# Dense mixture: routing in four rounds of 8 tiles instead of two of 16, bias matrix cleared by DMA

**Profiler page.** One profiled execution on the slowest core, in us unless ns is written; L12 is line 12 of the kernel. 1 busy time (PEld: TensorE's weight loads), 2 busy tenths in 40 slices (PEclk: granted clock), 3 DMA queues, 4 the chain that ended last, 5 costly groups with the idle time before them and its releaser, 6 DMA issues. The chain is left out here.

```text
span 3760.6 us, 107741 instructions
## 1 busy us (share of the span) xinstructions
PE 2615.3 (70%) x40100; PEld 2212.0 (59%) x40101; DVE 2149.7 (57%) x5877; ACT 1147.8 (31%) x2653; POOL 1445.3 (38%) x1531
## 2 busy tenths in 40 slices
PE   5768842665666565566548688829977788878898
PEld 5657732555555555565437577728865666656686
DVE  5645544655666556666546555565445656655653
ACT  2335521222222222222014255512223333333221
POOL 3768753111111111111115768832324444444333
PEclk8879975666667666666558789959966878877799
DMA  8368881000000000000026378860000000000001
GB/s 286 127 153 146 137 196 31 3 3 4 3 4 3 4 3 4 4 3 3 3 95 211 129 150 149 132 169 1 1 24 1 0 0 0 0 0 0 25 1 45
DMA packets 195703, 211.86 MB, mean 56 GB/s; under 512 B 20891, under 2 KB 186651, under 8 KB 195267
## 3 DMA queue, kind: packets, MB, share of 16 engines
q1 hardware_dynamic: 141506, 130.25, 11.8%
q0 software_dynamic: 53760, 75.53, 11.1%
HBM read 95.06 MB, written 110.66 MB: 55 GB/s over the span
## 5 line engine op out<-in xcount | busy, mean ns | idle before, releaser
L409 POOL DMA_INDIRECT routed_sum<-s_ffn_staged,s_ffn_tokens x288 | 448.3, 1557 | 137.1 <-issue 65.6
L1924 POOL TENSOR_TENSOR s_attn_S_decayed<-s_attn_S,s_attn_chunk_decay 128x128 f32<-128x128 f32 x128 | 62.2, 486 | 858.7 <-DVE s_attn_S L2260 858.7
L400 POOL DMA_INDIRECT routed_rows<-s_ffn_rowbuf,s_ffn_index x256 | 258.3, 1009 | 129.1 <-issue 71.9
L967 DVE SCALAR_TENSOR_TENSOR x<-s_ffn_y_ps,s_ffn_combine,x 128x256 f32<-128x256 f32 x320 | 154.8, 484 | 183.6 <-PE s_ffn_y_ps L1063 180.4
L858 POOL TENSOR_TENSOR x<-x,s_ffn_part 128x256 f32<-128x256 f32 x192 | 141.5, 737 | 288.3 <-DVE x L1030 269.6
L1063 PE MATMUL s_ffn_y_ps<-s_ffn_w_hi,s_ffn_xT_hi 128*128 128x512 f32 x512 | 218.8, 427 | 0.0
L2390 PE MATMUL s_attn_bank<-s_attn_aq_mid,s_attn_w_mid 32*32 32x48 f32 x4096 | 96.0, 268 | 162.3 <-DVE s_attn_aq_mid L2190 76.9
L1063 PE MATMUL s_ffn_y_ps<-s_ffn_w_lo,s_ffn_xT_hi 128*128 128x512 f32 x512 | 206.2, 403 | 0.0
L1063 PE MATMUL s_ffn_y_ps<-s_ffn_w_hi,s_ffn_xT_lo 128*128 128x512 f32 x512 | 204.1, 399 | 0.0
L646 PE MATMUL s_ffn_bank<-s_ffn_gu_hi,s_ffn_xT_hi 128*128 x576 | 186.9, 324 | 14.7 <-DVE s_ffn_xT_lo L601 6.1
L2390 PEld LDWEIGHTS s_attn_bank<-s_attn_aq_mid,s_attn_w_mid 32*32 32x32 f32 x4096 | 83.7, 154 | 191.8 <-issue 191.6
(11 more groups left out here) (428 smaller groups left out, 8468.0 us busy)
## 6 DMA issues: line engine op xcount, KB each, us to landing
s_ffn_staged<-routed_rows SPq DMA_DIRECT2D x288, 144.0 KB
routed_sum<-s_ffn_blank SPq DMA_DIRECT2D x6, 4224.0 KB, 27.6
s_ffn_gu_hi<-routed_sum SPq DMA_DIRECT2D x8, 1024.0 KB, 12.0
s_ffn_gu_lo<-routed_sum SPq DMA_DIRECT2D x8, 1024.0 KB, 11.9
routed_rows<-s_ffn_pad SPq DMA_DIRECT2D x34, 144.0 KB, 1.8
routed_sum<-s_ffn_staged,s_ffn_tokens POOLq DMA_INDIRECT x288
x<-in_L_attn_x_dram SPq DMA_DIRECT2D x8, 512.0 KB, 7.5
s_ffn_staged<-n_L_ffn_expert_gate_dram SPq DMA_DIRECT2D x16, 256.0 KB, 4.4
```

Of the source, the lines that this page charges most:

```text
L400: nc.gpsimd.indirect_dma_start(rows_dram, bass.IndirectOffsetOnAxis(index[:, n, t, k:k + 1], 0), rowbuf[:, at + t, :], None).then_inc(scat ...
L409: nc.gpsimd.indirect_dma_start(accs[n % ACCS], bass.IndirectOffsetOnAxis(tokens[:, n:n + 1], 0), y[:, n % RING, :], None, compute_op=ALU.a ...
L967: nc.vector.scalar_tensor_tensor(x[:, t, :], y, combine[:, t, e:e + 1], x[:, t, :], ALU.mult, ALU.add).then_inc(weighed, 1)
```

**Starting point.**

| | before |
|---|---|
| median of 3 runs | 3764.73 us |
| the profiled execution | 3762.21 us, its span 3760.6 us |
| busy share of the span: PE, DVE, ACT, POOL | 70%, 57%, 31%, 38% |
| fourth stage: first VectorE operation, first product | at 2506.73, at 2538.69 us |
| last stage: first VectorE operation, first product | at 3497.08, at 3529.02 us |
| last stage: first weight converted for the split (start, duration) | 3503.21, 1.06 us |
| last stage: memset of the bias matrix on GpSimd (start, duration) | 3508.33, 3.51 us |
| last stage: first routing, first operation, start of the sum of exponentials | at 3529.26, at 3530.87 us |
| PE busy in 3497 to 3529, 3540 to 3596, 3596 to 3650 | 20.91 of 32, 55.94 of 56, 54.00 of 54 us |
| DVE busy in the same | 30.33, 28.86, 31.46 us |
| granted clock in the same | 0.54, 0.94, 1.00 |

**Reference program.**

```python
xn      = layernorm(x)                          # over 256
logits  = xn @ gate_w.T + gate_b                # 10 choices
prob    = softmax(logits)
combine = prob[:8] where among the top 2 of 10, divided by their sum, times 0.5
x       = x + sum_e combine[e] * (xn @ expert_w[e] + expert_b[e])   # 8 experts, all computed
```

**Modification.** The rounds of routing have 8 tiles instead of 16, so four pairs are prepared ahead of the loop and three rounds of four pairs inside it, on tiles 0 to 3, 8 to 11 and 16 to 19. The statistics of tiles 16 to 31 move into the loop, as do two calculations of 1 / deviation. The bias matrix is half as wide and is cleared by a DMA from a constant in DRAM instead of a GpSimd memset. The bias matmul reads 64 partitions instead of 128.

```diff
--- before.py
+++ after.py
@@ -765,10 +765,11 @@
     nc = g.nc
     ET, E, TOP, PAIR = 8, 10, 2, 2
     NU = ET // PAIR
-    HALF = tiles // 2
-    PAIRS, HALF_PAIRS = tiles // 2, tiles // 4
+    HALF = tiles // 4
+    ROUNDS = tiles // HALF
+    PAIRS, HALF_PAIRS = tiles // 2, HALF // 2
     W = 2 * D
-    LN_PARTS = ((0, 4), (4, 8), (8, HALF), (HALF, tiles))
+    LN_PARTS = ((0, 4), (4, 8), (8, 16), (16, 24), (24, tiles))
     VECTOR_OPS, SCALED = 6, 3
     PARTS = 3
     a = g.args
@@ -788,14 +789,14 @@
         top8 = st.sb("top8", [P, HALF, 8])
         total, n_above = st.sb("total", [P, HALF]), st.sb("n_above", [P, HALF])
         combine = st.sb("combine", [P, tiles, ET])
-        cT = st.sb("cT", [P, 2, P])
+        cT = st.sb("cT", [P, ROUNDS, P])
         xn, x32 = st.sb("xn", [P, 2, W]), st.sb("x32", [P, 2, W])
         xT_hi, xT_lo = (st.sb(f"xT_{p}", [P, PAIRS, W], F32R) for p in ("hi", "lo"))
         part = st.sb("part", [P, PARTS, SCALED, D])
         y_ps = [st.ps(f"y_ps{b}", [P, 512]) for b in range(4)]
         xT_ps = [st.ps(f"xT_ps{b}", [P, 512]) for b in range(2)]
         logit_ps, bias_ps = st.ps("logit_ps", [P, 512]), st.ps("bias_ps", [P, 512])
-        cT_ps = logit_ps[:, 512 - P:]
+        cT_ps = logit_ps[0:HALF * ET, 512 - P:]
 
         router_loaded, small_loaded = sem("router_loaded"), sem("small_loaded")
         bias_cleared, bias_loaded = sem("bias_cleared"), sem("bias_loaded")
@@ -822,7 +823,8 @@
                 for k in range(KC):
                     w = a["L1_ffn_expert_w"][u * PAIR:(u + 1) * PAIR, k * P:(k + 1) * P, :].rearrange("e p n -> p e n")
                     sp.dma_start(staged[:, u, k, :].rearrange("p (e n) -> p e n", n=D), w).then_inc(w_loaded[u], 16)
-            sp.wait_ge(bias_cleared, 1)
+            sp.dma_start(bias_rows[:], g.consts["zeros"].unsqueeze(1).broadcast_to([P, HALF, D])).then_inc(bias_cleared, 16)
+            sp.wait_ge(bias_cleared, 16)
             for t in range(HALF):
                 sp.dma_start(bias_rows[t * ET:(t + 1) * ET, t, :], a["L1_ffn_expert_b"]).then_inc(bias_loaded, 16)
             sp.wait_ge(bias_loaded, 16 * HALF)
@@ -843,13 +845,13 @@
 
             invert_deviation(0)
             invert_deviation(1)
-            invert_deviation(2)
-            nc.gpsimd.memset(bias_rows[:], 0.0).then_inc(bias_cleared, 1)
             for u in range(NU):
                 split_low(u)
-            invert_deviation(3)
+            invert_deviation(2)
 
             for t in range(tiles):
+                if t in (HALF // 2, HALF + HALF // 2):
+                    invert_deviation(3 + t // HALF)
                 pool.wait_ge(weighed, VECTOR_OPS * (t + 1))
                 for n in range(SCALED):
                     pool.wait_ge(evicted, SCALED * t + n + 1)
@@ -872,7 +874,7 @@
 
             def weights_out(h):
                 act.wait_ge(cT_done, h + 1)
-                nc.scalar.copy(cT[:, h, :], cT_ps).then_inc(cT_copied, 1)
+                nc.scalar.copy(cT[0:HALF * ET, h, :], cT_ps).then_inc(cT_copied, 1)
 
             for p in range(HALF_PAIRS):
                 copies(p)
@@ -891,10 +893,10 @@
                     at_least(act, gathered, SCALED * (t - PARTS + 1))
                     nc.scalar.mul(part[:, t % PARTS, u - 1, :], y_ps[u][:, D:2 * D],
                                   combine[:, t, 2 * u + 1:2 * u + 2]).then_inc(evicted, 1)
-                    if u == 1 and h == 0 and j < HALF_PAIRS:
-                        copies(HALF_PAIRS + j)
-                    if u == 1 and h == 0 and j == HALF_PAIRS + 1:
-                        exponentials(1)
+                    if u == 1 and h + 1 < ROUNDS and j < HALF_PAIRS:
+                        copies(HALF_PAIRS * (h + 1) + j)
+                    if u == 1 and h + 1 < ROUNDS and j == HALF_PAIRS:
+                        exponentials(h + 1)
 
         @block.vector
         def _(dve):
@@ -972,21 +974,17 @@
             measure(4, 5, 6, 7)
             normalise(0)
             normalise(1)
-            measure(8, 9, 10, 11)
+            chain(dve, nc.vector.memset(restart[:], 1.0))
+            chain(dve, nc.vector.memset(restart[:, :, 0:1], 0.0))
             x_low(0)
             normalise(2)
-            measure(12, 13, 14, 15)
+            measure(8, 9, 10)
             x_low(1)
             normalise(3)
-            for p in range(2, HALF_PAIRS):
-                x_low(p)
-                if p + 2 < HALF_PAIRS:
-                    normalise(p + 2)
-                if p < 6:
-                    measure(*range(8 + 4 * p, 12 + 4 * p))
-                if p == 6:
-                    chain(dve, nc.vector.memset(restart[:], 1.0))
-            chain(dve, nc.vector.memset(restart[:, :, 0:1], 0.0))
+            measure(11, 12, 13)
+            x_low(2)
+            measure(14, 15)
+            x_low(3)
             centre(0)
             normalise(HALF_PAIRS)
             probabilities(0)
@@ -998,9 +996,10 @@
 
             for t in range(tiles):
                 h, j = t // HALF, t % HALF
-                if t == HALF:
-                    dve.wait_ge(routed, 2)
+                if j == 0 and h > 0:
+                    dve.wait_ge(routed, h + 1)
                 n = 0
+                side = h + 1 < ROUNDS
                 for u in range(NU):
                     dve.wait_ge(y_done, t * NU + u + 1)
                     accumulate(t, n, y_ps[u][:, 0:D], 2 * u)
@@ -1008,23 +1007,28 @@
                     if u == 0:
                         accumulate(t, n, y_ps[u][:, D:2 * D], 1)
                         n += 1
-                        if h == 0 and j == HALF_PAIRS + 1:
-                            centre(1)
-                    if u == 1 and h == 0:
+                        if side and j == HALF_PAIRS:
+                            centre(h + 1)
+                    if u == 1 and side:
                         if j < HALF_PAIRS - 1:
-                            normalise(HALF_PAIRS + j + 1)
+                            normalise(HALF_PAIRS * (h + 1) + j + 1)
+                        if j == HALF_PAIRS + 1:
+                            probabilities(h + 1)
                         if j == HALF_PAIRS + 2:
-                            probabilities(1)
+                            compare()
                         if j == HALF_PAIRS + 3:
+                            weigh(h + 1)
+                            if h + 2 < ROUNDS:
+                                normalise(HALF_PAIRS * (h + 2))
+                    if u == 2 and side:
+                        if j == HALF_PAIRS + 1:
                             pick()
-                        if j == HALF_PAIRS + 4:
-                            compare()
-                        if j == HALF_PAIRS + 5:
+                        if j == HALF_PAIRS + 2:
                             settle_ties()
-                        if j == HALF_PAIRS + 6:
-                            weigh(1)
-                if h == 0 and j < HALF_PAIRS:
-                    x_low(HALF_PAIRS + j)
+                        if h < 2 and j < HALF_PAIRS:
+                            measure(16 + HALF * h + 2 * j, 17 + HALF * h + 2 * j)
+                if side and j < HALF_PAIRS:
+                    x_low(HALF_PAIRS * (h + 1) + j)
                 dve.wait_ge(bias_done, t + 1)
                 at_least(dve, weighed, t * VECTOR_OPS + n)
                 nc.vector.tensor_tensor(x[:, t, :], bias_ps[:, 0:D], x[:, t, :], ALU.add).then_inc(weighed, 1)
@@ -1075,7 +1079,7 @@
             pe.wait_ge(xlo_done, HALF_PAIRS)
             for t in range(tiles):
                 h, j = t // HALF, t % HALF
-                side = h == 0 and j < HALF_PAIRS
+                side = h + 1 < ROUNDS and j < HALF_PAIRS
                 for u in range(NU):
                     if t == 0:
                         pe.wait_ge(w_lo, u + 1)
@@ -1083,7 +1087,7 @@
                         pe.wait_ge(xlo_done, t // 2 + 1)
                     products(t, u)
                     if u == 0 and side:
-                        transposes(HALF_PAIRS + j)
+                        transposes(HALF_PAIRS * (h + 1) + j)
                 if j == 0:
                     pe.wait_ge(routed, h + 1)
                     nc.tensor.transpose(cT_ps, combine[:, h * HALF:(h + 1) * HALF, :].rearrange("p t e -> p (t e)"),
@@ -1091,9 +1095,9 @@
                     pe.wait_ge(cT_copied, h + 1)
                     pe.wait_ge(bias_loaded, 16 * HALF)
                 if side:
-                    logits(HALF_PAIRS + j)
+                    logits(HALF_PAIRS * (h + 1) + j)
                 at_least(pe, weighed, t * VECTOR_OPS)
-                nc.tensor.matmul(bias_ps[:, 0:D], cT[:, h, :], bias_rows[:, j, :], start=True, stop=True
+                nc.tensor.matmul(bias_ps[:, 0:D], cT[0:HALF * ET, h, :], bias_rows[0:HALF * ET, j, :], start=True, stop=True
                                  ).then_inc(bias_done, 1)
             pe.wait_ge(w_lo, NU)
 
@@ -2532,6 +2536,7 @@
         "identity": np.eye(P, dtype=np.float32),
```

(1 more changed line is left out.)

**After the run.** About level: a run takes 0.35% more time than it did.

The changed kernel took 3778.08 us (median of 8 runs, 3767.24 to 3786.18) against 3763.41 us for the kernel before (8 runs, 3758.44 to 3773.32). The ratio is 1.0035, 95% interval 1.0019 to 1.0051: 0.35% slower, about 13 us. Forecast were 15 us the other way.

What follows compares the result with a forecast made beforehand. Layer norm, transposes and routing bound the time ahead of the loop, TensorE in it. 14.4 - 5.3 - 1.6 = 7.5 us per stage, 15 for both: 3764.7 - 15 = 3749.7; predicted 3750 us, between 3742 and 3758.

Steps and rivals of the forecast that it cites:

- what the change adds on TensorE: In the loop: transposes and logits on 12 tiles instead of 8, 5.3 us, and two more hand-overs, 1.6 us, per stage.
- the gain ahead of the loop: Ahead of the last stage's loop: combine weights ready at 3523 in place of 3537.3, 14.4 us gained per stage.
- the last split: Ahead of the loop: GpSimd's splits start at 3504.3, catch one or two normalises, the last at about 3515.5.
- the queued normalise: Ahead of the loop: the normalise queued before the softmax follows the rstd of tiles 8 to 15 (3517.5), at 3518.2.
- the first tile's 24 products: Before the combine weights are ready: these products, about 9 us, fit inside the 14.4 us gained.
- carrying tiles: In the loop: four more tiles with transposes and logits, 7.37 us against 6.04 plain, cost 5.3 us a stage.
- the hand-overs: In the loop: two more hand-overs of combine weights cost 0.8 us each, 1.6 us in all per stage.
- VectorE's inserted work: In the loop: VectorE's measuring and routing fit in its idle half and should cost nothing.
- the clear by DMA: Bias matrix: the 1 MB clear is awaited only by the bias rows, needed late; the 3.51 us memset is removed.
- strongest rival: In the loop: statistics hold a PSUM bank, 1.5 us in 8 tiles, 12 us a stage, 3774; slower given 0.05.

**Why the prediction was wrong.**

The main cause of the measured 13 us loss is the bias matmul. With 8 tiles a round, 8 tiles x 8 experts fill 64 partitions instead of 128, and the diff cuts its operands to those 64. Each time TensorE goes from the 128-row products to this 64-row matmul and back, the weight load on either side no longer runs under the matmul ahead of it (gaps of 0.37 and 0.33 us in front of the two loads). That makes a plain tile 6.42 us instead of 6.03 and a carrying one, which also does the transposes and logits of two later tiles, 7.63 instead of 7.37: about 20 x 0.39 + 12 x 0.26 = 11 us a stage, 22 us in both.

Two opposite edits show it, each against runs of the kernel before measured with it. With the matmul over 128 partitions again, nothing else changed but the zeros that fill it, the kernel took 3746.29 us, 0.9961 of the kernel before (interval 0.9946 to 0.9976). With only the 64-partition form put into the kernel before, which leaves out the bias of every second group of 8 tiles, it took 3784.31 us, 1.0071 (1.0048 to 1.0094).

It is the change of form that costs, not a partition count under 128 or slow work inside: in one run each, 96 partitions gave 3750.49 us and a plain tile of 6.02 us, and a second 64-partition matmul behind the first added 0.41 us to a tile, no more than the 0.43 us of a 128-partition one. The Trainium skill, TensorE: Matmul & The Clock Gate, "Why this matters for your kernels", says that a single matmul over 32 partitions takes as long as one over 128. At 64 partitions the trace agrees for a matmul that has no change of form ahead of it (376 ns in the median for the second of the two, 379 for one over 128); what was lost lies in its neighbours.

**Failed: what the change adds on TensorE.** The prediction added transposes, logits and hand-overs, and took the bias matmul as unchanged; it never priced the operands cut to 64 partitions, which the diff shows. The missing term is about 22 us by the tile steps. Between the kernels with and without the form the two mixture stages differ by 18.8 us in the traces of the changed kernel and by 21.3 in those of the kernel before. The times say more: 1.0035 - 0.9961 is 28 us and 1.0071 is 27 us, each uncertain by 8 to 9 us.

**Right: the gain ahead of the loop.** Forecast were combine weights 26 us into the stage in place of 40.3, a gain of 14.4; they came at 25.6 us. Up to the products of the second tile the last stage gained 14.3 us, the fourth 15.3. The pieces held too: one normalise of two tiles caught by the splits (2.80 us), the last split ending at 3534.9 (18.1 us into the stage, 18.4 forecast), the queued normalise waiting for the new 1 / deviation, and the routing behind it 4.8 us (4.7 forecast). One piece missed: the first tile's 24 products were to fit inside the gain, but ended 2.5 us after the combine weights (at 3544.8, weights at 3542.3). What followed was faster than before: the wait for ScalarE's copy took 1.33 us in place of 2.36, the logits 1.03 in place of 1.55, the bias 0.62 in place of 1.05. The forecast had neither this loss nor this gain; that they nearly cancelled was luck.

**Right: carrying tiles.** Four more tiles with a pair at 7.37 instead of 6.04 us were priced at 5.3 us a stage. With the 128-partition matmul back, that is what they took.

**Too low: the hand-overs.** A hand-over is the point where TensorE transposes a round's combine weights and waits for ScalarE's copy of them. Two more at 0.8 us each were forecast. The one inside the loop before fell on a plain tile; the new ones at tiles 8 and 16 fall on a carrying tile, where ScalarE copies the combine weights and scales products before it copies the transposed x for the logits, so that TensorE waits for that copy. Tile 8 took 9.32 us instead of 7.63, which is 1.7 each and 3.4 a stage in place of 1.6; with 128 partitions it was 9.04 against 7.37, the same.

**Right: VectorE's inserted work, and the clear by DMA.** The prediction's strongest rival was that statistics between two accumulations would hold a bank of products and stop TensorE for 1.5 us in each of 8 tiles. They cost nothing: with the 128-partition matmul a carrying tile with two statistics takes 7.37 us, as one without them before. The time did come out slower, near the 3774 us of that rival, but by another way. That the clear would be over before it was needed held as well: the last of the bias rows behind it were issued at 3533.4, and TensorE's last wait before the first bias matmul, at 3547.4, was for ScalarE's copy.

The sum with the two corrected terms: per stage 14.4 - 5.3 - 3.4 = 5.7 gained and 11 lost, so 5 us slower a stage, 11 for both; measured were 13. Without the form's cost it would be 11 us faster, where the ratio with 128 partitions says 15. The traces show less of a loss than the sum: the two mixture stages went from 511.4 to 517.4 us, and to 498.6 with 128 partitions. Part of that difference is the granted clock of each stage's second tile, which no term of the sum has. In the last stage this tile took 9.53 us in the kernel before, at a clock of 0.76, and the usual 7.65 us in the changed kernel, at 1.00; in the fourth stage it took 8.34 us at 0.88 before and 9.19 us at 0.82 after. Against the usual 7.37 and 7.63 us that is some 1.6 us less in the changed kernel.

**Of the 15 us that the corrected kernel gains, part is the memset.** With only the clear by DMA, the kernel before took 3754.45 us, 0.9983 (0.9970 to 0.9996), about 6 us less. By subtraction some 9 us are left for the shorter rounds and the new order of GpSimd's work; that the parts add up so was not shown.

Open: outside the two mixture stages the changed kernel's profiled execution took 3265.0 us, against 3241 to 3254 in six other traces, most of it in the attention stage, where the granted clock averaged 0.61 and not 0.62. The kernel with 128 partitions, which has the same code there, took 3252.0. So it looks like the spread between executions, which is 20 us over the runs of the kernel before; one trace per kernel can't show it.

**What to carry to other kernels.**

When a tiling change shrinks an operand, look at every matmul it feeds: one whose partition count falls to 64 between full-height matmuls costs more than it did, about 0.4 us a time here. Pad it with zeros to the full height; the rows of zeros cost nothing here (a plain tile of 6.03 us, as before). Price the time between neighbouring instructions, not the duration of the one that became smaller, and put hand-overs on iterations that carry nothing else: 0.6 to 0.8 us there, 1.7 us on a carrying tile.

**What the runs showed of the hardware that was not expected.**

- Between full-height matmuls, one 64-partition matmul cost 0.39 us on a plain tile and 0.26 where it followed the small logits matmuls. With 96 partitions the plain tile took 6.02 us, so the cost was nil.
- A normalise of two tiles took 0.73 us alone and 5.91, 4.79 or 2.80 us beside GpSimd's memset and splits: each of its two operations waited for the end of a GpSimd operation (3.51 or 2.4 us). Taking away the memset let the second wait fall on a split instead. The Trainium skill, SBUF — State Buffer, "SBUF: two separate sides", describes the port pair that VectorE and GpSimd share as an exclusive lock held for a whole instruction, and says that on VectorE's side only some kinds of operation take it. These rows agree: the normalise was held up, while four statistics took their usual 1.39 us beside the same splits.
- Single carrying tiles behind a hand-over ran at a lower granted clock in some stages and not in others. With the bias over 128 partitions, the one behind tile 16 of the last stage took 8.93 us in place of 7.36, with a clock of 0.56 over 3 us; in the changed kernel the same tile, behind the same wait of 1.3 us, took 7.64. What decides it stays open.
